# The first group's maximum tiles moved in between the last batch's projections

### What is the reference?

```python
xn = layernorm(x)
att  = where(causal, (xn@Wq+bq)(xn@Wk+bk)^T / 4, -inf)      # per head
attc = (xn@Wcq+bcq)(ctx@Wck+bck)^T / 4
y = softmax(att) @ (xn@Wv+bv) + softmax(attc) @ (ctx@Wcv+bcv)
x = x + tanh(g_xattn) * (y @ Wp + bp)
logits = layernorm(x) @ router_w.T
w = softmax(top2(logits)); out_e = gelu(layernorm(x) @ w1[e]) @ w2[e]
x = x + tanh(g_ffn) * sum(w * out_of_the_chosen_two)
```

### What does the change do?

On both engines that take part, the 27 first tiles are split by `EARLY`: none after projection 0 of the last batch, one after each of projections 1 to 11, and the remaining 16 after that. They use banks 0 to 2, where the transposes stood, in place of 4 to 6. The matmuls of the constants are issued in batch 1, after its first v projection, into bank 7; VectorE's part of them stands between batch 0 and batch 1 (bias sums) and between batch 1 and batch 2 (all else). The waits for the last evictions and for the router weights now stand behind the first tiles.

```diff
+        first_tiles = max_tiles(0) + [("turn_max", 0, 0)]
+        EARLY = [0] + (NPJ - 1) * [1]
+        EARLY.append(AHEAD - sum(EARLY))
 ... VectorE
-                projections(0)
-                for b in range(1, B - 1):
-                    projections(b)
-                transposed_low(B - 1)
-                for n in range(NPT):
-                    projected(B - 1, n)
-                (bias sums, tbp, count, steps, earlier, token, unused, wr_hi, wr_lo)
+                def first_maxima(n):
+                    for k in range(sum(EARLY[:n]), sum(EARLY[:n + 1])):
+                        consume(0, None, first_tiles[k], (k, k % RING), 0)
-                for n, tile in enumerate(max_tiles(0) + [("turn_max", 0, 0)]):
-                    consume(0, None, tile, (n, RING_BANK + n % RING), 0)
+                projections(0)
+                (bias sums)
+                projections(1)
+                (tbp, count, steps, earlier, token, unused, wr_hi, wr_lo,
+                 from bank[:, SUM_BANK] in place of banks 0 and 1)
+                for b in range(2, B - 1):
+                    projections(b)
+                transposed_low(B - 1)
+                for n in range(NPJ):
+                    if n < NPT:
+                        projected(B - 1, n)
+                    first_maxima(n)
+                first_maxima(NPJ)
 ... TensorE
+                def constants():
+                    pe.wait_ge(s_bsum, 3)
+                    (six matmuls into bank[:, SUM_BANK, 0:C])
+                    last.then_inc(s_brow, 1)
+                    pe.wait_ge(s_mask, 5)
+                    (two matmuls into bank[:, SUM_BANK, C:C + P + 1]).then_inc(s_count, 1)
+                def first_maxima(n):
+                    for k in range(sum(EARLY[:n]), sum(EARLY[:n + 1])):
+                        if k == 0:
+                            pe.wait_ge(s_trlo, B * 3)
+                            pe.wait_ge(s_stack[0], 16 * LOADS)
+                        tile_of(0, k, k % RING, first_tiles[k])
                 def projections(b, last_batch):
                     for n in range(NPJ):
 ...
+                        if last_batch:
+                            first_maxima(n)
+                        if b == 1 and n == NPT:
+                            constants()
-                (the constants' eight matmuls, behind the waits on s_pjlo, s_vout, s_bsum)
-                pe.wait_ge(s_wrc, 2)
-                pe.wait_ge(s_stack[0], 16 * LOADS)
-                for n, tile in enumerate(max_tiles(0) + [("turn_max", 0, 0)]):
-                    tile_of(0, n, RING_BANK + n % RING, tile)
+                projections(B - 1, True)
+                first_maxima(NPJ)
+                pe.wait_ge(s_pjlo, B * NPT)
+                pe.wait_ge(s_vout, B * TT)
+                pe.wait_ge(s_wrc, 2)
                 n, max_ring = batch(0, True, False, NM)
```

More of the change, by code:

```diff
@@ L1011, in _ @@
[L1011 to L1026, removed]
@@ L1277, in batch @@
                     return link, n
-                for n, tile in enumerate(max_tiles(0) + [("turn_max", 0, 0)]):
-                    consume(0, None, tile, (n, RING_BANK + n % RING), 0)
+                projections(0)
+                dve.wait_ge(s_tbp, 16 * 9)
+                dve.tensor_tensor(bias_y[:], bias_v[:, 0], bias_v[:, 1], ALU.add).then_inc(s_bsum, 1)
+                dve.wait_ge(s_bsum, 1)
+                by = bias_y[:].unsqueeze(2).broadcast_to([P, KT, P])
+                dve.tensor_copy(bias_hl[:, 0], by).then_inc(s_bsum, 1)
@@ new lines, in _ @@
+                dve.wait_ge(s_bsum, 2)
+                dve.tensor_tensor(bias_hl[:, 1], by, bias_hl[:, 0], ALU.subtract).then_inc(s_bsum, 1)
+                projections(1)
+                dve.wait_ge(s_brow, 1)
+                dve.wait_ge(s_count, 1)
+                dve.tensor_tensor(tbp[:], tbp[:], bank[:, SUM_BANK, 0:C], ALU.add).then_inc(s_bsum, 1)
+                dve.wait_ge(s_bsum, 4)
+                dve.tensor_scalar(tbp[:], tbp[:], tanh_g[:, 0:1], None, ALU.mult).then_inc(s_tbp, 1)
@@ new lines, in _ @@
+                dve.wait_ge(s_tbp, 16 * 9 + 1)
+                dve.wait_ge(s_count, 1)
+                dve.tensor_copy(count[:, 0:32], bank[:, SUM_BANK, C:C + 32])
+                dve.tensor_copy(count[:, 32:33], bank[:, SUM_BANK, C + P:C + P + 1]).then_inc(s_countc, 1)
+                dve.tensor_copy(count_h[:], bank[:, SUM_BANK, C:C + P]).then_inc(s_countc, 1)
+                dve.wait_ge(s_countc, 2)
+                dve.tensor_scalar(steps[:], count[:, 0:16], float(P), None, ALU.mult).then_inc(s_countc, 1)
@@ new lines, in _ @@
+                dve.tensor_tensor(earlier[:], count[:, 0:NE].unsqueeze(2).broadcast_to([P, NE, NE]),
+                                  count[:, 0:NE].unsqueeze(1).broadcast_to([P, NE, NE]), ALU.is_gt).then_inc(s_countc, 1)
+                dve.wait_ge(s_countc, 4)
+                for p in range(2):
+                    dve.scalar_tensor_tensor(out=token[p][:], in0=steps[:, 0:N_OF[p]], scalar=1.0,
+                                             in1=count[:, 32:33].broadcast_to([P, N_OF[p]]), op0=ALU.add,
+                                             op1=ALU.add).then_inc(s_countc, 1)
+                    dve.scalar_tensor_tensor(out=unused[p][:], in0=count[:, 0:SLOTS_OF[p]], scalar=float(P),
+                                             in1=count[:, 32:33].broadcast_to([P, SLOTS_OF[p]]), op0=ALU.mult,
+                                             op1=ALU.add).then_inc(s_countc, 1)
@@ new lines, in _ @@
+                dve.wait_ge(s_countc, 8)
+                for p in range(2):
+                    dve.tensor_scalar(unused[p][:], unused[p][:], float(2 * N_OF[p] * P + 1), None,
+                                      ALU.add).then_inc(s_countc, 1)
+                dve.wait_ge(s_wr, 16 * KT)
+                dve.tensor_copy(wr_hi[:], wr[:]).then_inc(s_wrc, 1)
+                dve.wait_ge(s_wrc, 1)
+                dve.tensor_tensor(wr_lo[:], wr[:], wr_hi[:], ALU.subtract).then_inc(s_wrc, 1)
+                for b in range(2, B - 1):
+                    projections(b)
@@ L1422, in turn @@
                     last.then_inc(s_tr, 1)
+                def constants():
+                    pe.wait_ge(s_bsum, 3)
+                    for k in range(KT):
+                        for w, l in ((0, 0), (1, 0), (0, 1)):
+                            last = pe.matmul(bank[:, SUM_BANK, 0:C], bias_hl[:, l, k, :], wp[:, w, k, :],
+                                             start=(k == 0 and w == 0 and l == 0), stop=(k == KT - 1 and l == 1))
+                    last.then_inc(s_brow, 1)
+                    pe.wait_ge(s_mask, 5)
+                    pe.matmul(bank[:, SUM_BANK, C:C + P], ones[:], before[:], start=True, stop=True)
+                    pe.matmul(bank[:, SUM_BANK, C + P:C + P + 1], before[:], ones[:, 0:1], start=True, stop=True).then_inc(s_count, 1)
+                def first_maxima(n):
[4 more added lines that the diff above has]
+                        tile_of(0, k, k % RING, first_tiles[k])
                 def projections(b, last_batch):
@@ L1656, in batch @@
                     return n, max_ring
-                pe.wait_ge(s_stack[0], 16 * LOADS)
-                for n, tile in enumerate(max_tiles(0) + [("turn_max", 0, 0)]):
-                    tile_of(0, n, RING_BANK + n % RING, tile)
+                turn(0)
+                projections(0, False)
+                for b in range(1, B - 1):
+                    projections(b, False)
+                projections(B - 1, True)
[3 more added lines that the diff above has]
+                pe.wait_ge(s_wrc, 2)
                 n, max_ring = batch(0, True, False, NM)
```

### Where does the old version spend its time?

One profiled execution on the slowest core, in us unless ns is written; L12 is line 12 of the kernel. 1 busy time (PEld: TensorE's weight loads), 2 busy tenths in 40 slices (PEclk: granted clock), 3 DMA queues, 4 the chain that ended last, 5 costly groups with the idle time before them and its releaser, 6 DMA issues.

```text
span 668.4 us, 14169 instructions
## 1 busy us (share of the span) xinstructions
PE 588.3 (88%) x5538; PEld 313.9 (47%) x5538; DVE 512.7 (77%) x1093; ACT 384.3 (57%) x568; POOL 259.9 (39%) x298
## 2 busy tenths in 40 slices
PE   3899789999999999999999998998799879896881
PEld 2555423333334343334333333332298768786771
DVE  4666686899998888997988988977457676764873
ACT  4555303755665666675576665758765556553551
POOL 5100001133122243321424232344656888885851
PEclk9999956999999999999999999999999999997997
DMA  6889800121112322212421220301012232227544
GB/s 150 284 278 378 272 1 1 35 93 64 53 57 81 121 94 72 95 36 81 139 69 68 87 95 33 96 33 32 20 52 77 73 100 81 79 74 240 169 129 149
DMA packets 54594, 69.21 MB, mean 104 GB/s; under 512 B 7937, under 2 KB 45441, under 8 KB 54529
## 3 DMA queue, kind: packets, MB, share of 16 engines
q1 hardware_dynamic: 50112, 56.26, 25.7%
q0 software_dynamic: 4416, 12.06, 6.2%
HBM read 43.92 MB, written 24.38 MB: 102 GB/s over the span
## 4 chain that ended last, share of the span: by engine, by line
PE 52%; DVE 18%; POOL 12%; DMA 8%; issue 5%; ACT 3%; SPq 2%; DVEq 0%; POOLq 0%; ACTq 0%
PE bank L1604 12%; DVE negmax L1050 7%; POOL ys_dram L780 6%; PE bank L1488 5%; PE bank L1493 5%; PE bank L1647 5%; POOL v_all L771 4%; PE bank L1650 4%; PE bank L1501 3%; PE bank L1450 3%; DMA v_all<-x_dram,source 3%; DMA v_all<-x_dram,v_all 3%; PE bank L1457 2%; PE bank L1683 2%; PE bank L1559 2%
## 5 line engine op out<-in xcount | busy, mean ns | idle before, releaser
L864 ACT ACTIVATE probs_mem<-bank 128x1024 f32<-128x1024 f32 (+3 forms) x256 | 211.7, 865 | 158.8 <-PE bank L1650 157.9
L1050 DVE TENSOR_REDUCE negmax<-bank 128x1 f32<-128x512 f32 x256 | 159.8, 681 | 7.0 <-PE bank L1493 6.5
L1604 PE MATMUL bank<-probs_mem,v_all 128*32 128x512 f32 (+3 forms) x1024 | 116.8, 528 | 3.5 <-POOL probs_mem L729 2.1
L1647 PE MATMUL bank<-qk 64*128 64x512 f16 (+3 forms) x512 | 116.9, 344 | 1.6 <-ACT probs_mem L864 1.3
L1650 PE MATMUL bank<-maxrow,pick 64*128 64x512 f16 (+3 forms) x512 | 115.2, 340 | 0.0
L1493 PE MATMUL bank<-qk 64*128 64x512 f16 x256 | 92.0, 397 | 9.1 <-DVE negmax L1050 6.3
L728 POOL TENSOR_TENSOR pool_tick<-half_neg 128x1 f32<-128x1 f32 x64 | 13.1, 205 | 183.2 <-ACT probs_mem L864 182.5
L1683 PE MATMUL bank<-v_all,qk 128*128 128x128 f16 x1104 | 71.6, 223 | 0.3 <-issue 0.2
L1693 PE MATMUL bank<-qk,v_all 128*128 128x256 f16 x552 | 68.4, 274 | 1.2 <-DVE v_all L1299 1.2
L1683 PEld LDWEIGHTS bank<-v_all,qk 128*128 128x128 f16 x1104 | 66.0, 100 | 0.9 <-issue 0.6
L1299 DVE TENSOR_TENSOR v_all<-v_all 128x512 f16<-128x512 f32 x46 | 34.0, 738 | 40.5 <-ACT v_all L899 40.4
(11 more groups left out here) (211 smaller groups left out, 879.1 us busy)
## 6 DMA issues: line engine op xcount, KB each, us to landing
k_dram<-arena SPq DMA_DIRECT2D x32, 256.0 KB, 3.3
qk<-q_dram SPq DMA_DIRECT2D x16, 512.0 KB, 4.1
qk<-k_dram SPq DMA_DIRECT2D x16, 512.0 KB, 4.8
w_early<-in_L_ffn_w_dram SPq DMA_DIRECT2D x16, 512.0 KB, 3.7
q_dram<-arena SPq DMA_DIRECT2D x16, 256.0 KB, 3.3
probs_mem<-ys_dram SPq DMA_DIRECT2D x6, 512.0 KB, 6.8
arena<-in_x_dram SPq DMA_DIRECT2D x4, 512.0 KB, 4.4
xa<-in_x_dram SPq DMA_DIRECT2D x4, 512.0 KB, 3.9
```

What stands on the lines that cost most here:

```text
L864: act.activation(probs[:, u % 4, 2 * pair:2 * pair + 2, 0:n], bank[:, 2 * pair:2 * pair + 2, 0:n], ACT.Exp).then_inc(s_exp, 1)
L1050: ins = dve.tensor_reduce(negmax[:, par, q, c:c + 1], bk_, X, ALU.max, negate=True)
L1604: last = pe.matmul(bank[32 * j:32 * j + 32, SUM_BANK, q0:T], v_all[:, b if g >= 0 else b - 1, half, kt, h:h + 32], probs[:, kt, j, 0:T - q ...
L1647: pe.matmul(bank[:, j, 0:T - q0], k_st[rows_of(j), g, half, piece, kt * P:(kt + 1) * P], q_st[rows_of(j), g, half, piece, q0:T], start=Tru ...
```

### How long did it take before?

| what | before |
|---|---|
| time, median of 3 | 671.84 us (671.56 to 674.73) |
| the profiled execution's own time | 670.17 us |
| its span | 668.4 us |
| TensorE busy | 588.3 us, 88% |
| VectorE busy | 512.7 us, 77% |
| ScalarE busy | 384.3 us, 57% |
| GpSimd busy | 259.9 us, 39% |
| mean granted TensorE clock | 0.962 |

### What did the forecast say?

Projections were taken as bound by TensorE, the first maximum tiles mostly by VectorE's reductions, with little overlap. Gains 9.2 + 3.3 less costs 3.7 + 0.3 make 8.5 us, so 663.3 us, between 659.8 and 666.5.

### Faster or slower?

Faster: a run takes 1.0% less time than it did.

| | before | after |
|---|---|---|
| time, median | 671.70 us (668.75 to 674.73, 4 runs) | 664.19 us (662.07 to 665.36, 4 runs) |
| the profiled execution's own time | 670.17 us | 665.36 us |
| its span | 668.4 us | 663.6 us |
| mean granted TensorE clock | 0.962 | 0.970 |

The ratio after to before is 0.9897, 95% interval 0.9855 to 0.9938: 7.5 us faster at the medians, 4.2 to 9.7 us by the interval. A later comparison of the same two kernels gave 662.57 to 669.79 us, 0.9886 (0.9842 to 0.9929).

What follows compares the result with a forecast made beforehand.

Steps and rivals of the forecast that it cites:

- The mechanism: Last batch's projections, constants and first maximum tiles: three stages of 13.40, 4.3 and 19.4 us with little overlap would overlap.
- the sum: Whole kernel: 9.2 + 3.3 - 3.7 - 0.3 = 8.5 us gained, so 663.3 us.
- The constants: Between last projections and first tiles: 4.3 us go, about 1 us of TensorE returns in batch 1; 3.3 us gained.
- How many tiles are hidden: Maximum stage: eleven tiles leave, ten ahead of the sixteen cross reductions and the first of these; 9.2 us gained.
- What the tiles cost TensorE: Between the last batch's projections: seven tiles at 0.22 and four diagonal ones at 0.54 make 3.7 us at full clock.
- short waits: Last batch's projections with tiles between: TensorE still sets the stage, with perhaps 0.3 us lost where projections are short.
- The clock: Outside the sum: a low TensorE clock that ends earlier could give 1 to 3 us more.
- The operands: Early tiles' operands: asked for at 46 us, 16 us before they are needed, so no transfer holds the tiles up.
- the attention behind: Attention after the maximum tiles: bound by TensorE, it should pass the gain on.
- The rival: Last batch's projections: waits on VectorE halve the clock, their 13.3 us double, about 676 us; any slower result 0.03.

### Why was the prediction right?

The forecast was 663.3 us from 671.8; measured were 664.19 us from 671.70, and 662.57 from 669.79 in a second comparison. The mechanism was right: the two engines' work overlaps. But the sum was 2.0 us too large up to the first maxima, by one tile too many and by a cost on TensorE that was set too low, and the granted clock, which was kept outside of the sum, moved the time behind them by -0.6 to +1.6 us. That the median came within 0.9 us of the forecast is partly luck.

**The main cause: VectorE's and TensorE's work, in turns before, overlaps now, and it is two halves of equal size.** In the last batch's projections TensorE is busy for 18.51 of 18.52 us while VectorE works 14.06 us beside it, and the 4.3 us in which TensorE waited for VectorE's work on the constants are gone. Between the start of the last batch's projections and the reading of the first maxima the kernel before took 37.12 us and the changed one 29.89, each within 0.01 us in a second trace. With only the constants moved it was 32.52, with only the tiles moved 33.25. So the constants alone give 4.6 us in this stretch (3.9 net of what they take in batch 1) and the tiles alone 3.9, and both together 7.2, or 6.5 net.

**The constants.** Expected was 3.3 us net: the 4.3 us gap goes, 1 us comes back in batch 1. Measured, with the constants alone moved: 4.60 us gone, of which 4.32 are the gap and 0.28 a slightly shorter tile stage behind it, and 0.74 us back (the way from batch 1's first projection to batch 2's is 29.69 to 46.03 = 16.34 us before, 30.45 to 47.53 = 17.08 after). The step held; the return into batch 1 was charged 0.3 us too high. VectorE's part fell into its idle time as said. This is the chain around that place in the changed kernel, where the six bias matmuls (L1438) and the two for the counts stand between v projections and VectorE's small operations do not appear:

```profile
40.16 1.16 PE bank L1486 x9
41.31 0.66 PE bank L1438 x6
41.97 0.06 PE bank L1442
...
42.03 1.99 PE bank L1486 x18
```

**How many tiles are hidden.** The forecast let eleven tiles leave the stage of maxima, for 9.2 us. The eleventh stands behind the last projection, where the order of instructions is the same as if it had stayed in the tail; its reduction of 0.6 us was still in the tail of sixteen. Ten tiles left, worth 88.67 - 80.06 = 8.6 us. And the eleventh tile's matmul with the small VectorE operation behind it, which had been inside these 8.6 us, take 0.5 us of their own now (82.39 to 82.92). This step was wrong.

**What the tiles cost TensorE.** The forecast charged 3.7 us for eleven tiles between the projections, 0.22 for one of the seven plain ones and 0.54 for one of the four diagonal ones, and 0.3 for short waits; for the ten tiles that were hidden that is 3.5 + 0.3. The stage grew from 13.36 to 18.52 us, so by 5.2. TensorE was busy for 18.51 of 18.52 us, so it is not a wait, and 1.7 us are left to explain. The mis-sized term is the change between 128-row matmuls (projections, and the `ident_bf` matmul of a diagonal tile) and 64-row matmuls (scores): a tile of 512 columns took 0.32 us here where 0.22 had been charged, and the six projection matmuls behind it 1.40 us in place of 1.30. That is 0.10 to 0.11 us for each change. Six plain tiles and ten places behind tiles give 6 x 0.10 + 10 x 0.10 = 1.6 us, nearly all of the 1.7. The change inside a diagonal tile was in its 0.54 us already, and this price held: 0.21 and 0.33 us. The 0.22 was a misreading that came out as the price without the changes by luck: neighbouring tiles work on different halves of the rows and run side by side, so 0.45 us for two tiles at the start of the stage was no price of single ones. With the ten tiles in five pairs the stage took 17.27 us, 1.25 less: three changes in and three out are spared, and two plain tiles of different halves took 0.33 us together.

The Trainium skill, TensorEngine Tiling (Array Packing), section "Key Properties", says that changing the tiling mode drains the engine, and that different tiles can load weights and multiply in parallel. The traces here agree: a change cost 0.10 to 0.11 us, though they do not show what that time goes into, and the two halves together took 0.33 us against 0.32 for one.

**The sum up to the first maxima.** Forecast 9.2 + 3.3 - 3.7 - 0.3 = 8.5. Measured: 8.6 for ten tiles, 4.3 for the gap, less 5.2 for the stage's growth and 0.5 for the first cross tile's matmul and the small VectorE operation behind it, make 7.2; less 0.74 in batch 1 is 6.5 us. So the sum was 2.0 us too large: 1.4 by what ten tiles cost TensorE (5.2 in place of 3.8), 0.9 by the eleventh tile (0.6 and 0.5, less the 0.2 charged for it), less the 0.3 us by which the constants' return into batch 1 was charged too high.

**The clock.** The forecast put 1 to 3 us on top for a low clock that ends earlier, outside of the sum. In the kernel before the clock was at its lower level (1.2 of 2.4 GHz) from 81.8 to 112.5 us, in both traces; in the changed kernel from 87.6 to 108.1 in one trace and from 84.7 to 101.7 in the other. What counts is how much of it lies behind the first maxima, where attention keeps TensorE busy (9.92 of 10.50 us from 94.5 us on, at half clock): 13.0 us before, 14.3 and 8.7 us after. The way from the first to the second group's maxima is 23.0 us before, 23.6 and 21.4 after. The other four kernels measured fit: 6.7 to 8.2 us of low clock behind the first maxima, and 20.9 to 21.1 us of way. So one execution of the changed kernel lost 0.6 us there and the other won 1.6: its gain at the second group's maxima was 122.50 - 117.34 = 5.2 us in the first trace and 122.51 - 114.32 = 8.2 us in the second. The span's gain of 4.8 us in one pair of traces and of 7.7 in the other follows from that: of the 3.0 us between 5.2 and 8.2, 2.2 are the clock and 0.8 the opening. The Trainium skill, TensorE: Matmul & The Clock Gate, in its part on the clock gate, says of a kernel's start that the number of matmuls at the lower clock varies from run to run of the same kernel. Here the time at the lower level varied in the middle of one: 20.5 and 17.0 us in this kernel's two traces, while the kernel before had 30.7 us twice. The low clock in the tail itself costs almost nothing, as VectorE sets the pace: with TensorE kept busy there by matmuls whose results are not used, its clock stayed at the upper level to 94.6 us, the first maxima came only 0.45 us sooner, and the kernel took 662.30 us (671.90 for the kernel before beside it), which is not apart from the changed kernel's time.

**The opening.** 0.8 us of the difference between the first two traces lies ahead of all that was changed: batch 1's projections began at 30.45 us and not 29.69. In the second pair they began at 29.66 and 29.67. The changed kernel shows both times, so it is not the change's.

**The operands and the attention behind.** The forecast had no tile wait for a transfer, and none did: TensorE was busy throughout. The attention was expected to pass the gain on, and it passed the gain on: in the second pair it is 8.2 us at the second group's maxima and 7.7 us at the end of the span, through some 540 us of further work. The rival, a clock that falls inside the projections and makes the time 676 us, did not come: the granted clock was 1.00 over the whole stage of 18.52 us.

What is open: why the clock of the changed kernel came back at such different moments. The work ahead of it in the two traces is the same, and no run here isolates what sets the moment. In five of the six traces with something moved it came back 6.7 to 8.7 us behind the first maxima, and 13.0 us behind them in both traces of before; that the change itself brings it back sooner is likely from that, but not shown.

### What carries over to other kernels?

Where a stage bound by VectorE follows one bound by TensorE, interleaving is paid for on the engine that is full. Count the moved matmuls at what they cost between their new neighbours, not between their own kind. Scores of 64 rows between projections of 128 rows cost 0.10 to 0.11 us for each change here, so put them in groups, and in groups that use both halves of the rows: pairs in place of single tiles brought the first maxima 1.25 us closer, though the whole time does not tell the two kernels apart. A tile that comes behind the last piece of the host stage hides nothing; and serial small operations that need nothing late, such as the constants here, gave as much as the interleaving (3.9 us each, alone and net) for an easier edit.

### What was not expected of the hardware?

- Two 64-row tiles of 512 columns on different halves of the rows took 0.33 us together, one alone 0.32 (full clock), each with one change from 128 rows in it.
- A change between 128-row and 64-row matmuls cost 0.10 to 0.11 us, at both levels of the clock: at the lower one a 512-column `ident_bf` matmul behind 64-row ones took 0.54 us in the kernel before (84.42 us), where twice the full-clock time of 0.21 to 0.22 us without a change is about 0.43 us, an estimate.
- The clock held at its upper level through a tail in which added matmuls kept TensorE busy for 0.90 or more of each us from 82.4 to 91 us, and fell at 94.6 us; of the two times 2 us from 90 to 94 TensorE had worked 1.08 and 0.96.
